# An attention step whose reciprocal row sums are written spread by VectorE and turned by TensorE

## The chip, the cores and the metric

The kernel runs on all 8 cores of one Trainium2 chip, each with its own four of the 32 batch elements to finish; the part that concerns this document is computed by every core for all 32. The metric is the device time in microseconds of the slowest core, as the median of several runs.

## The reference, cut to what matters

Four graph layers follow each other, each with a residual and a layer norm. The change lies in the first, a block of attention over 256 nodes with 4 heads of 32 channels, for 32 batch elements:

```python
xp = jnp.einsum('mn,bnf->bmf', L_norm, x)
h = _layernorm(xp @ Wc + bc, g1, be1)
x1 = jax.nn.relu(h) + x
q = (x1 @ Wq).reshape(B, N, H, hd).transpose(0, 2, 1, 3)      # H = 4, hd = 32
k, v = ...                                                    # the same with Wk, Wv
scores = jnp.einsum('bhnd,bhmd->bhnm', q, k) / np.sqrt(hd)
scores = jnp.where(adjacency[None, None] > 0, scores, -1000000000.0)
attn = jax.nn.softmax(scores, axis=-1)
o = jnp.einsum('bhnm,bhmd->bhnd', attn, v)
o = o.transpose(0, 2, 1, 3).reshape(B, N, D) @ Wo + bo
x2 = _layernorm(x1 + o, g2, be2)
m = gelu(x2 @ W1 + b1) @ W2 + b2
return _layernorm(x2 + m, g3, be3)
```

The softmax divides by the sum of each row of exponentials. In the kernel this division is made late, on the output of the attention.

## The kernel before, in words

Before the loop some matrices are prepared (to about 65 us); after it (from about 460 us) come a batch norm, a second attention and recurrent cells. Between them runs a loop over the 32 batch elements, written as a software pipeline: each engine has an order written out by hand (`ORDER_A`), a list of steps with an offset in batches, and one turn of the list handles two batches. Semaphores tie the engines together; an engine carries out its own list strictly in order.

One batch passes these steps around the change. TensorE (PE) forms the scores of the four heads (step S, L924) in four PSUM banks. VectorE (DVE) adds the mask and takes the negative row maxima (steps S0 to S3, L1333). ScalarE (ACT) takes exponentials and accumulates the row sums `rsum`, of shape 128 rows x 4 heads x 2 halves (L664). PE turns the exponentials (steps P0 to P3, L933) and ACT copies them to `PTs` (L677). DVE takes the reciprocals of the row sums (step rec, L1325) into `rinv`. In step PV (function `PV` of the PE part) PE then fills bank `Ob`: its right half receives the reciprocals, spread over the partitions, by eight small products with the identity (L948), and its left half receives attention times values (L953). ACT copies the right half to `Rs` (L685), DVE multiplies the left half by it (step oT, L1342), and PE goes on with the output projection (step wo, L963 to L965) in the same bank. DVE then takes the statistics (st2, L1275, L1278), POOL the inverse deviation (rs2, L517, L518), and DVE normalises (n2, L1284).

In DVE's list the step rec stands twice a turn: once between st4 and t4 (L1373), u4 (L1384) and S2, and once between z1 (L1309) and u1 (L1293), n2. The step rec waits for the four exponentials of its batch and for step PV of an earlier batch, which read the same buffer of `rinv`; PV waits for rec, and so do the exponentials of a later batch, which overwrite the buffer of `rsum`. In PE's list PV follows S directly in one half of the turn, and follows S and x2t (two transposes, L880) in the other. L1275 also serves st3, which reads what step w2 (L994) of PE leaves.

Of the kernel before, what the change touches and what calls it, by code (L numbers as in the profile page):

```python
# [16 lines left out]
P = 128  # L17
# [3 lines left out]
N = 256  # L21
J = N // P
D = 128
HEADS = 4
HD = D // HEADS
# [85 lines left out]
def wait(eng, s, v):  # L111

    if v > 0:
        eng.wait_ge(s, v)
# [70 lines left out]
def build(nc, t, out):  # L185

    with ExitStack() as ctx:
        def sb(name, shape, dt=F32, scope=ctx):
            return scope.enter_context(nc.sbuf_tensor(name, shape, dt))
# [4 lines left out]
        def sems(prefix, names):  # L194
            return {k: sem(f"{prefix}_{k}") for k in names}
# [9 lines left out]
        ident = sb("ident", [P, P])  # L205
# [65 lines left out]
        sa = ExitStack()  # L271
# [19 lines left out]
        V = [tiles(f"V{i}") for i in range(2)]  # L291
        nmax = sb("nmax", [P, HEADS, J], scope=sa)
        rsum = [sb(f"rsum{i}", [P, HEADS, J], scope=sa) for i in range(2)]
        rinv = [sb(f"rinv{i}", [P, HEADS, J], scope=sa) for i in range(2)]
        Ex = [sb(f"Ex{i}", [P, J, N], scope=sa) for i in range(HEADS)]
        Rs = sb("Rs", [P, N], scope=sa)
        oT = sb("oT", [P, N], scope=sa)
# [34 lines left out]
        Ob, Hb = bank[6], bank[7]  # L332
# [27 lines left out]
        dve = sems("dve", ["e2", "st1", "z1", "e1", "rinv", "oT", "st2", "n2", "st3", "t4", "u4", "st4", "bnH"])  # L360
# [426 lines left out]
        def _(pt):  # L787
# [57 lines left out]
            for k in range(SQUARINGS):  # L845
# [10 lines left out]
                for m in range(J):  # L856
                    bk = (Sb, Pb)[k % 2][m]
                    for c in range(J):
                        mm = pt.matmul(bk[:, 0:N], src[:, c, m * P:(m + 1) * P], src[:, c, :],
                                       start=(c == 0), stop=(c == J - 1))  # L860
# [77 lines left out]
            def PV(b, par):  # L938

                for h in range(HEADS):  # L940
                    pt.wait_ge(act_PT[h], b + 1)
                pt.wait_ge(act["v"], b + 1)
                pt.wait_ge(dve["rinv"], b + 1)

                wait(pt, dve["n2"], b)
                for j in range(J):
                    for h in range(HEADS):
                        pt.matmul(Ob[h * HD:(h + 1) * HD, N + j * P:N + (j + 1) * P],  # L948
                                  rinv[par][:, h, j:j + 1].broadcast_to([P, HD]), ident[:], start=True, stop=True,
                                  skip_group_check=True)  # L950
                for k in range(J):
                    for h in range(HEADS):
                        mm = pt.matmul(Ob[h * HD:(h + 1) * HD, 0:N], V[par][:, k, h * HD:(h + 1) * HD],  # L953
                                       PTs[par][:, k, h, :], start=(k == 0), stop=(k == J - 1),
                                       skip_group_check=True)
                mm.then_inc(pe["PV"], 1)
# [46 lines left out]
            def l1(b, par):  # L1003
                pt.wait_ge(act["agg"], b + 1)
                wait_bank(wb_before[par], WB_FREED, "l1", b)
                for c in range(HC):
                    mm = pt.matmul(Wb[par][:, c * N:(c + 1) * N], V1[:, c * P:(c + 1) * P], aggT[par][:],  # L1007
                                   start=True, stop=True)
                mm.then_inc(pe["l1"], 1)

            steps = {"x1t": x1t, "qk": qk, "v": v, "S": S, "PV": PV, "wo": wo, "x2t": x2t, "w1": w1,
                     "w2": w2, "agg": agg, "l1": l1}
            for h in range(HEADS):
# [134 lines left out]
        def _(d):  # L1148
# [171 lines left out]
            def rec(b, par):  # L1320

                for h in range(HEADS):
                    d.wait_ge(act_exp[h], b + 1)
                wait(d, pe["PV"], b - 1)
                d.reciprocal(rinv[par][:], rsum[par][:]).then_inc(dve["rinv"], 1)  # L1325

            def S(h):
                def step(b, par):
# [65 lines left out]
            def l1(b, par):  # L1394

                if par:
                    d.wait_ge(act["l1"], b + 1)
                    for c in range(HC):
                        e = d.bn_stats(bnH[:, c, b // 2, :], Hall[:, c, b - 1:b + 1, :].rearrange("p b n -> p (b n)"))  # L1399
                        chain(e) if c < HC - 1 else e.then_inc(dve["bnH"], 1)  # L1400

            steps = {"u1": du1, "st1": dst1, "z1": dz1, "e2": de2, "e1": de1, "rec": rec, "oT": PV, "st2": dst2, "n2": dn2, "st3": dst3, "t4": dt4, "u4": du4, "st4": dst4, "bnH": l1}
            for h in range(HEADS):
                steps[f"S{h}"] = S(h)
# [162 lines left out]
```

## Time and profile before

| | |
|---|---|
| median of 3 runs | 614.77 us (614.67 to 614.94) |
| the profiled execution | 615.13 us |
| its span on the slowest core (core 3) | 613.3 us |
| spans of the eight cores | 611.4 to 613.3 us |
| PE busy in the span | 565.3 us |
| DVE busy | 433.2 us |
| ACT busy | 425.5 us |
| POOL busy | 234.4 us |

The profile is of one execution, on its slowest core. The busy time of an engine is the time in which at least one of its instructions runs. PEld is the loading of the stationary operand, beside PE's products. Lines are those of the kernel before. Names of tiles lack their buffer numbers, and all PSUM banks go by the name bank. An fp32 product is recorded as two passes.

### The profile page before, as it was taken

Reading aid. Unit: us, or ns where it says so; the run is one execution under the profiler, and the core shown is the slowest. Engines: PE = TensorE matmul, PEld = TensorE weight load, DVE = VectorE, ACT = ScalarE, POOL = GpSimd, SP = SyncE. Lnnn points to the kernel's source line nnn. Section 1 sums busy time; section 2 is a strip of 40 time slices with the busy share of each in tenths; the row PEclk is TensorE's granted clock in tenths of the full one; section 3 lists DMA queues with packets and bytes.
Section 4 is the critical chain, followed back from the end, with each engine's and each line's share of the span. In section 5 each row is a group of like instructions: output and inputs, shape, how many; then the busy total and the mean of one; then the engine's idle time right before and its main releaser. Section 6 shows DMA issues by size and latency. Waiting matters only on the chain.

```text
span 613.3 us, 14419 instructions; the slowest of 8 cores (611.4 to 613.3 us)
## 1 busy us (share of the span) xinstructions
PE 565.3 (92%) x4610; PEld 460.2 (75%) x4610; DVE 433.2 (71%) x1758; ACT 425.5 (69%) x1163; POOL 234.4 (38%) x461
## 2 busy tenths in 40 slices
PE   4999799999999999999999999999989998999993
PEld 3989798767877777787787787787668645896882
DVE  5531744888888889989989989987766446473446
ACT  1444366878988988988888888888862772727662
POOL 1222343275365375374374374373254004030111
PEclk9999999999999999999999999999999999899987
DMA  8940000011011011011010010000000000000001
GB/s 250 323 124 0 2 2 2 3 35 35 3 36 35 2 37 34 3 37 27 11 36 23 16 36 16 21 3 1 3 1 2 0 0 1 1 2 1 1 0 35
DMA packets 14011, 18.38 MB, mean 30 GB/s; under 512 B 880, under 2 KB 10864, under 8 KB 13296
## 3 DMA queue, kind: packets, MB, share of 16 engines
q1 hardware_dynamic: 13936, 17.46, 9.9%
q8 instruction: 37, 0.61, 0.4%
q14 instruction: 38, 0.31, 0.2%
HBM read 16.94 MB, written 0.52 MB: 28 GB/s over the span
## 4 chain that ended last, share of the span: by engine, by line
PE 53%; DVE 13%; ACT 6%; issue 4%; POOL 2%; POOLq 0%; DVEq 0%; ACTq 0%
PE bank L933 8%; PE bank L924 5%; PE bank L1032 5%; PE bank L1007 4%; PE bank L994 4%; PE bank L1123 4%; PE bank L888 4%; DVE bnH L1399 2%; PE bank L953 2%; PE bank L875 2%; DVE bank L1333 2%; PE bank L965 2%; PE bank L910 2%; PE bank L911 2%; PE bank L880 2%
## 5 line engine op out<-in xcount | busy, mean ns | idle before, releaser
L664 ACT ACTIVATE Ex<-bank,nmax 128x256 f32<-128x256 f32 x256 | 119.4, 480 | 41.9 <-DVE nmax L1333 41.9
L1333 DVE CUSTOM_DVE_ANT_0 bank<-bank,MaskBias 128x256 f32<-128x256 f32 x256 | 101.4, 450 | 23.5 <-PE bank L924 22.6
L677 ACT ACTIVATE PTs<-bank 128x512 f32<-128x512 f32 x128 | 74.0, 625 | 3.0 <-PE bank L933 2.8
L517 POOL TENSOR_TENSOR ve<-mv,eps 128x2 f32<-128x2 f32 x104 | 21.8, 210 | 141.9 <-DVE mv L1278 141.0
L518 POOL TENSOR_TENSOR rs<-ve,nhalf 128x2 f32<-128x2 f32 x104 | 72.8, 700 | 8.1
L933 PE MATMUL bank<-ident,Ex 128*128 128x128 f32 x512 | 71.4, 275 | 1.5 <-ACT Ex L664 1.5
L933 PEld LDWEIGHTS bank<-ident,Ex 128*128 128x128 f32 x512 | 59.2, 140 | 9.2 <-ACT Ex L664 4.7
L664 ACT ACTIVATION_READ_ACCUMULATOR Ex<-bank,nmax 128x1 f32 x256 | 54.0, 211 | 0.0
L1275 DVE BATCH_NORM_STATS2 bn<-bank 128x6 f32<-128x128 f32 x128 | 31.6, 289 | 18.7 <-PE bank L994 13.7
L505 POOL TENSOR_TENSOR Hall<-rows,Yt 128x512 f32<-128x512 f32 x16 | 20.8, 1299 | 55.0 <-ACT Yt L621 55.0
L924 PE MATMUL bank<-QK 32*128 32x256 f32 x512 | 36.7, 399 | 3.3 <-issue 1.6
L888 PE MATMUL bank<-AhT,Xn 128*128 128x256 f32 x128 | 36.2, 405 | 1.7 <-POOL Xn L566 1.7
L994 PE MATMUL bank<-weights,hT 128*128 128x128 f32 x256 | 37.3, 275 | 0.0
L1333 DVE DVE_READ_ACCUMULATOR2_ANT nmax<- 128x1 f32 x256 | 36.0, 141 | 0.0
L1007 PE MATMUL bank<-aggT,weights 128*128 128x256 f32 x128 | 33.9, 388 | 1.5 <-DVE n L1373 0.4
L924 PEld LDWEIGHTS bank<-QK 32*128 32x128 f32 x512 | 23.9, 184 | 14.5 <-issue 14.0
L1284 DVE TENSOR_SCALAR n<-bank,mv,rs 128x128 f32<-128x128 f32 x64 | 23.2, 404 | 16.0 <-POOL rs L518 16.0
L888 PEld LDWEIGHTS bank<-AhT,Xn 128*128 128x128 f32 x128 | 21.7, 189 | 16.4 <-issue 11.5
L994 PEld LDWEIGHTS bank<-weights,hT 128*128 128x128 f32 x256 | 33.8, 192 | 0.1
L983 PE MATMUL bank<-x2T,weights 128*128 128x256 f32 x128 | 33.1, 381 | 0.8 <-DVE x2T L1359 0.8
L953 PE MATMUL bank<-PTs,V 128*32 128x256 f32 x512 | 33.6, 379 | 0.0
L528 POOL TENSOR_TENSOR rs<-ve,nhalf 128x2 f32<-128x2 f32 x32 | 22.2, 695 | 29.0 <-DVE ve L1300 29.0
(244 smaller groups left out, 1426.2 us busy)
## 6 DMA issues: line engine op xcount, KB each, us to landing
Tring<-in_xT SPq DMA_DIRECT2D x16, 256.0 KB, 3.3
Xring<-in_x SPq DMA_DIRECT2D x16, 256.0 KB, 4.3
Hall<-in_xT SPq DMA_DIRECT2D x1, 2048.0 KB, 18.9
weights<-in_weights SPq DMA_DIRECT2D x1, 1152.0 KB, 10.8
Hall<-in_xT SPq DMA_DIRECT2D x1, 1024.0 KB, 13.4
Wih<-in_L_gnn_WihT SPq DMA_DIRECT2D x1, 1024.0 KB, 21.2
Whh<-in_L_gnn_WhhT SPq DMA_DIRECT2D x1, 1024.0 KB, 23.9
Hall<-in_xT SPq DMA_DIRECT2D x1, 768.0 KB, 8.0
```

The lines of the kernel that those rows point to most:

```text
L518: return g.tensor_tensor(out_, tmp, nhalf[:, 0:n_], ALU.pow)
L664: e = a.activation(Ex[h][:, j, :], Hd[h][:, j * N:(j + 1) * N], ACT.Exp, scale=-1.0, bias=nmax[:, h, j:j + 1], accum_out=rsum[par][:, h, j ...
L677: a.activation(PTs[par][:, :, h, :], Hd[h][:].rearrange("p (k n) -> p k n", k=J), ACT.Copy)\
L888: mm = pt.matmul(bk[:, 0:N], lhs[:, c, :], rhs[:, c, :], start=(c == 0), stop=(c == J - 1))
L924: mm = pt.matmul(Hd[h][:, j * N:(j + 1) * N], heads[:, 0, j * P:(j + 1) * P], heads[:, 1, :], start=True, stop=True)
L933: mm = pt.transpose(Hd[h][:, k * N + j * P:k * N + (j + 1) * P], Ex[h][:, j, k * P:(k + 1) * P], ident[:])
L953: mm = pt.matmul(Ob[h * HD:(h + 1) * HD, 0:N], V[par][:, k, h * HD:(h + 1) * HD], PTs[par][:, k, h, :], start=(k == 0), stop=(k == J - 1), ...
L983: mm = pt.matmul(Wb[par][:, c * N:(c + 1) * N], W1[:, c * P:(c + 1) * P], x2T[b % (2 * KEPT)][:], start=True, stop=True)
L994: mm = pt.matmul(Wb[par][:, j * P:(j + 1) * P], hT[b % KEPT][:, c, j * P:(j + 1) * P], W2[:, c, :], start=False, stop=(c == HC - 1), skip_ ...
L1007: mm = pt.matmul(Wb[par][:, c * N:(c + 1) * N], V1[:, c * P:(c + 1) * P], aggT[par][:], start=True, stop=True)
L1275: chain(d.bn_stats(bn[k][:, j, :], u[:, j, :]))
L1333: e = d.tensor_tensor_reduce(o, o, MaskBias[:, j, :], -1.0, LARGEST, ALU.add, ALU.min, nmax[:, h, j:j + 1])
```

## The change

The buffer `rinv` holds every reciprocal 32 times, once for each channel of its head, in an order of half, head, channel: 256 numbers a partition in place of 8. DVE writes it with one reciprocal whose input repeats each row sum 32 times. In PV, two transposes of 128x128, one for each half of the rows, take the place of the eight products that spread the numbers before.

```diff
-        rinv = [sb(f"rinv{i}", [P, HEADS, J], scope=sa) for i in range(2)]
+        rinv = [sb(f"rinv{i}", [P, J, HEADS, HD], scope=sa) for i in range(2)]
...
                 for j in range(J):
-                    for h in range(HEADS):
-                        pt.matmul(Ob[h * HD:(h + 1) * HD, N + j * P:N + (j + 1) * P],
-                                  rinv[par][:, h, j:j + 1].broadcast_to([P, HD]), ident[:], start=True, stop=True,
-                                  skip_group_check=True)
+                    pt.transpose(Ob[:, N + j * P:N + (j + 1) * P], rinv[par][:, j].rearrange("p h d -> p (h d)"),
+                                 ident[:])
...
-                d.reciprocal(rinv[par][:], rsum[par][:]).then_inc(dve["rinv"], 1)
+                sums = rsum[par][:].rearrange("p h j -> p j h").unsqueeze(3)
+                d.reciprocal(rinv[par][:], sums.broadcast_to([P, J, HEADS, HD])).then_inc(dve["rinv"], 1)
```

## Rows read from the trace of the kernel before

**Rows 1.** The page, busy time of each engine, share of the span.

```profile
PE 565.3 (92%) x4610; PEld 460.2 (75%) x4610; DVE 433.2 (71%) x1758; ACT 425.5 (69%) x1163; POOL 234.4 (38%) x461
```

**Rows 2.** One turn of the loop: busy PE, PEld, DVE, ACT, POOL, granted clock, DMA.

```profile
311.80:335.00 23.20, 22.57 (x214) 18.12 (x213) 20.59 (x94) 19.99 (x60) 11.94 (x25) 1.00 0.10 25
```

**Rows 3.** The chain that ended last, within that turn: start, length, what.

```profile
313.74 0.37 PE bank L880 x2
314.11 0.57 PE bank L948 x16
...
317.62 0.22 PE bank L880 x2
...
322.91 0.04 DVE bank L1333
...
326.46 0.29 DVE oT L1342
```

**Rows 4.** DVE's timeline: start, length, instruction, in brackets the idle time before it.

```profile
311.80 0.20 DVE L1325 RECIPROCAL rinv<-rsum 128x8 f32<-128x8 f32 x1
...
313.79 0.43 DVE L1333 CUSTOM_DVE_ANT_0 bank<-bank,MaskBias 128x256 f32<-128x256 f32 x1 [0.63 <-PE bank L924]
...
319.29 0.25 DVE L1278 BATCH_NORM_AGGREGATE mv<-bn 128x2 f32<-128x6 f32 x2
319.45 0.69 DVE L1309 SCALAR_TENSOR_TENSOR z<-u,rs,rows 128x128 f32<-128x128 f32 x2
320.07 0.19 DVE L1325 RECIPROCAL rinv<-rsum 128x8 f32<-128x8 f32 x1
...
321.68 0.73 DVE L1284 TENSOR_SCALAR n<-bank,mv,rs 128x128 f32<-128x128 f32 x2 [0.94 <-POOL rs L518]
...
330.50 0.50 DVE L1275 BATCH_NORM_STATS2 bn<-bank 128x6 f32<-128x128 f32 x2 [0.42 <-PE bank L994]
```

**Rows 5.** DVE's waits from 88 to 452 us: total, times, longest.

```profile
DVE bank L1333 <- PE bank L924: 18.4, 19, 5.5
DVE n L1284 <- POOL rs L518: 14.3, 15, 1.3
DVE bn L1275 <- PE bank L994: 11.3, 15, 1.8
```

**Rows 6.** PE's timeline in the same turn.

```profile
314.04 0.64 PE L948 MATMUL bank<-ident,rinv 128*32 128x128 f32 x16
...
322.78 0.64 PE L948 MATMUL bank<-ident,rinv 128*32 128x128 f32 x16
...
326.79 0.33 PE L963 MATMUL bank<-ident,x1T 128*128 128x128 f32 x1 [0.37 <-DVE oT L1342]
```

**Rows 7.** PE's groups by line and form: busy us, mean ns; idle before.

```profile
L948 PE MATMUL bank<-ident,rinv 128*32 128x128 f32 x512 | 20.6, 278 | 1.2 <-ACT PTs L677 0.7 <-DVE n L1284 0.4
L880 PE MATMUL bank<-ident,n 128*128 128x128 f32 x64 | 13.1, 286 | 0.0
```

**Rows 8.** DVE's groups by line and form: an elementwise product of two sizes.

```profile
L1498 DVE TENSOR_TENSOR ct<-Gt 128x512 f32<-128x512 f32 x2 | 1.4, 692 | 6.4 <-ACT Gt L766 6.4
L1498 DVE TENSOR_TENSOR ct<-Gt 128x128 f32<-128x128 f32 x2 | 0.6, 293 | 0.6 <-ACT Gt L766 0.5
```

**Rows 9.** The reciprocals by line: shortest, median and longest in ns.

```profile
L1325 DVE RECIPROCAL rinv<-rsum x32: 189/198/204, 88.2 to 450.5; 128x8 f32<-128x8 f32 x32
L1466 DVE RECIPROCAL rinv<-rsum x4: 153/155/157, 534.3 to 538.2; 128x2 f32<-128x2 f32 x4
L1166 DVE RECIPROCAL inv<-tot x1: 164/164/164, 8.8 to 8.8; 128x1 f32<-128x1 f32 x1
```

**Rows 10.** POOL's timeline: the start of a run of work, and rs2.

```profile
317.64 0.20 POOL L556 TENSOR_TENSOR nmu<-mv,minus 128x2 f32<-128x2 f32 x1 [2.50 <-DVE mv L1278]
...
320.44 0.36 POOL L517 TENSOR_TENSOR ve<-mv,eps 128x2 f32<-128x2 f32 x1
```

**Rows 11.** DVE's timeline near the start of the loop.

```profile
106.70 0.43 DVE L1333 CUSTOM_DVE_ANT_0 bank<-bank,MaskBias 128x256 f32<-128x256 f32 x1 [3.06 <-PE bank L924]
```

## The prediction

> **What bounds the kernel now.** I read the head of the page first [rows 1]. TensorE (PE) is busy for 92% of the span and VectorE (DVE) for 71%, so the average says that PE is the bound and that DVE has room. The change lives in one stage, though, the loop over batches, and the table of stretches shows that stage alone [rows 2]. One turn of the loop handles two batches and takes 23.2 us (311.8 to 335.0 is one turn). In it PE is busy for 22.6 us and DVE for 20.6 us: 97% and 89%. The reader is to see that DVE has only 2.6 us to spare per turn, 1.3 us per batch.
>
> Next comes the chain that ended last, for one such turn [rows 3]. It stays on PE, back to back, until the score products of the second batch (L924) end at 322.9. There it crosses to DVE, which runs the mask-and-maximum steps (L1333), two statistics and the step oT until 326.75, and only then does PE go on with L963, after 0.37 us of waiting for oT [rows 6]. So the chain is neither engine's alone.
>
> Last I read DVE's own timeline and waits [rows 4, 5]. In one turn there are three idle stretches worth the name: 0.63 us before the first mask step after PE's L924, 0.94 us before n2 (L1284), which waits for POOL's rs2, and 0.42 us before st3 (L1275), which waits for PE's L994. Everything else on DVE stands end to end. The two reciprocals of a turn (311.80 and 320.07) lie right in front of the first two of these waits.
>
> **The change, part by part.** *PE.* It loses eight products a batch, recorded as 16 passes, and gains two transposes. In the chain the 16 passes take 0.57 us [rows 3]. Two transposes of the same 128x128 shape (L880) take 0.22 us behind full-array work and 0.37 us directly behind the 32-row products of L924 [rows 3]; a transpose is one pass, as 64 records for the 64 issues of step x2t show against 512 for 256 [rows 7]. In the first batch of a turn the step PV follows L880, so I take 0.22 and PE saves 0.35 us; in the second it follows L924, so 0.37 and PE saves 0.20 us. That makes 16 x 0.55 = 8.8 us of PE time. None of it is counted as gain: after the first PV the chain's next PE work, the transposes of L933, waits for exponentials that follow the mask steps on DVE, which stand end to end from 313.79; after the second PV, PE already waits for oT [rows 3, 4, 6]. The cover is DVE; if DVE were quick, the 8.8 us would be what PE could give.
>
> *DVE.* The reciprocal keeps its place and its waits, but writes 256 elements a partition where it wrote 8. No row of before shows a reciprocal of more than 8. The two ends are far apart, and this is the number that decides. The lower end is an ordinary elementwise operation: 293 ns at 128 elements, 692 at 512 [rows 8], 1.04 ns an element, so 248 more elements add 0.26 us. The upper end comes from the reciprocals themselves [rows 9]: the longest with 8 elements (204 ns) less the shortest with 2 (153 ns), over 6 elements, is 8.5 ns an element, which adds 2.11 us. Compared like with like they agree better: those that start on an idle DVE take 164 ns with 1 element and up to 204 with 8, 5.7 ns each; those that start under the tail of the instruction ahead, as the one at 320.07 does [rows 4], take 155 with 2 and 189 with 8, 5.7 ns each again. The smallest slope in the same rows is (189 - 157) / 6 = 5.3. I take 5.7 ns, because all these rows are of this operation while the 1.04 is of another: 204 + 248 x 5.7 = 1618 ns, an addition of r = 1.41 us to each of 32 reciprocals, 45.1 us of DVE in all.
>
> On this step the Trainium skill speaks against the change: its page "VectorE: DVE Perf Modes", section "Walkthrough: the 8-slice pipeline in each mode", says that the reciprocal is an iterative divide with a repeat count of 8. With the 0.96 GHz of that page's section "Specifications" this would be 8.3 ns an element and r = 2.07, an estimate from the page, and the sum below would give 652 us. The trace agrees with it in kind, several times the 1.04 ns of an ordinary operation, and the rows above put the size nearer 5.7.
>
> *What the longer reciprocal meets.* Behind it in DVE's queue stand t4 and u4 in the first batch and u1 and n2 in the second. Its own reader, PV on PE, starts 2.24 and 2.71 us after the reciprocal's start [rows 4, 6] (314.04 and 322.78), and the new end is 1.62 us after; PV is not held. Two waits can absorb the addition. The mask step's wait for L924 moves only with PE, so it absorbs up to its size. The wait of n2 is for POOL, whose run of work begins when DVE's st4 is done at 317.6, ahead of the second reciprocal [rows 10]; POOL is then busy without a break up to rs2, so this one absorbs too. The third, for L994, does not: PE runs without a break from L963, which waits for oT, so both sides of that wait are late by the same amount.
>
> The sum, from the waits between 88 and 452 us, where all 32 reciprocals lie [rows 5]. The addition is 32 x 1.41 = 45.1 us. The waits for L924 are 18.4 us in 19. Two of them, 5.5 and 3.06 us at the start of the loop [rows 5, 11], swallow a whole addition each, 2.8 us, and the other 17 hold 18.4 - 8.6 = 9.8 us. The waits of n2 are 14.3 us in 15. What is left is 45.1 - 2.8 - 9.8 - 14.3 = 18.2 us. One turn says the same: 2 x 1.41 - 0.63 - 0.94 = 1.25 us longer, 24.4 us in place of 23.2. As a check, DVE alone needs 20.6 + 2.8 = 23.4 us a turn with no idle time at all, already more than the 23.2 us that a turn takes now.
>
> The profiled execution took 615.13 us with a span of 613.3, against a median of 614.77, so 615.13 + 18.2 = 633.3 for such an execution and, 0.36 less, **633.0 us** for the median. The bounds of the price give, by the same sum (30 r - 24.1), 15.2 us at 5.3 ns and 39.2 us at 8.5 ns: 630.0 and 654.0 us. If half of the 11.3 us of waits for L994 [rows 5] gave way as well, the low end would be 624.4.
>
> **The rivals.** *The reciprocal streams like any other operation.* One element a cycle, r = 0.26 us. Then 0.26 vanishes in waits of 0.63 and 0.94 and nothing is lost. PE's 0.35 us of the first batch can be passed on only where DVE has a gap in the run of steps that follows it, and between 313.79 and 321.68 no idle time is marked on it [rows 4]; with 0.1 us a turn, the least that a mark would show, the kernel comes to 614.77 - 16 x 0.1 = 613.2 us, and the most that PE could give is 614.77 - 8.8 = 606. The change helps below an addition of about 0.8 us, 24.1 / 30, an instruction of 1.0 us or 3.2 ns an element. For it speaks only that the reciprocals' rows are of 1 to 8 elements, far from 256, and differ by less than 0.05 us; against it that both pairs of rows give the same slope.
>
> *Eight steps an element.* A divider that needs eight steps of 1.04 ns [rows 8] for every element would make the instruction 204 + 248 x 8.3 = 2.26 us, r = 2.06, and 30 x 2.06 - 24.1 = 37.7 us: 652 us. The 8.5 of the rows' outer ends allows it, the like-with-like pairs do not.
>
> *The waits do not give way.* If the waits of DVE were round trips that move along with it, all 45.1 us would be added: 660 us. For it: POOL's rs2 does hang on DVE's st2 too. Against: rs2's start at 320.44 is set by POOL's own queue, 0.9 us after st2 ended at 319.54 [rows 4, 10].
>
> **How the numbers follow.** The forecast, a price between 5.3 and 8.5 ns with both waits absorbing, has 0.70, eight steps 0.10, waits that stay 0.08, a streaming reciprocal 0.12. A range of 625 to 655 us holds the first two and leaves out 0.20. A measurement of this kernel can tell 0.2%, 1.2 us, from no change. Of the streaming case, at 613.2, 1.6 us below, I count 0.07 as faster and 0.05 as the same; the rest, 0.88, is slower.
>
> **What would show it.** The reciprocal's mean in the profile after: 1.6 us bears the price out, 0.45 us the first rival, 2.3 us the second. DVE's busy time should rise by about 45 us to 478 and PE's fall by about 9. The wait of n2 for rs2 and the mask step's wait for L924 should all but vanish inside the loop, the wait for L994 should stay near 11 us, PE's wait for oT should grow, and a turn should take 24.4 us. The prediction is wrong if the instruction is near 1.6 us and a turn stays at 23.2, or if n2 still waits for POOL.

## The result and the profile after

The kernel after takes 631.1 us in the median against 615.1 us for the kernel before in the same set, six runs of each: 16.0 us longer, a ratio of 1.027 with a 95% interval of 1.0232 to 1.0307. The forecast was 633.0 us, 18.2 us longer, in a range of 625 to 655. The profiled execution took 631.28 us with a span of 629.5 on core 0, against 615.13 and 613.3 before.

One run of the kernel after (662.6 us, at a granted clock of 0.87 to 0.91 on four cores) is not in the ratio, and in the experiments most executions, of the kernel before too, take some 7 us longer on some cores, whose clock after the loop is lower (about 0.96 in place of 0.99 over the span), so below each time stands as a ratio to the kernel before on the same chip, and beside it the loop stretch, from the first reciprocal's start to the last one's, where the clock stays at 1.00.

The head of the page after, to hold against [rows 1]:

```profile
span 629.5 us, 13523 instructions; the slowest of 8 cores (625.5 to 629.5 us)
PE 565.7 (90%) x4162; PEld 454.4 (72%) x4162; DVE 474.7 (75%) x1758; ACT 424.9 (67%) x1163; POOL 234.0 (37%) x461
```

DVE has 41.5 us more, PE has 448 records less and still the same busy time, and the span is 16.2 us longer. The reciprocals by line (shortest, median, longest in ns, first and last start) answer to [rows 9]:

```profile
L1324 DVE RECIPROCAL rinv<-rsum x32: 1737/1749/1754, 88.9 to 464.7; 128x256 f32<-128x256 f32 x32
```

Their starts mark the loop stretch: 88.2 to 450.5 before, 88.9 to 464.7 after. The table of stretches, with busy time of PE, PEld, DVE, ACT and POOL and, last, granted clock, DMA share and GB/s, has it for the kernel before:

```profile
88.20:450.50 362.30, 349.17 (x3314) 281.02 (x3312) 304.84 (x1375) 307.67 (x896) 177.65 (x356) 1.00 0.08 19
```

and for the kernel after, with one turn of it below, to hold against [rows 2]:

```profile
88.90:464.70 375.80, 347.29 (x2879) 273.87 (x2878) 347.06 (x1374) 307.57 (x896) 177.13 (x356) 1.00 0.07 18
...
320.06:344.20 24.14, 22.42 (x185) 17.67 (x185) 23.19 (x92) 19.98 (x59) 11.88 (x25) 1.00 0.09 23
```

The loop stretch is 13.5 us longer. Of the other 2.7 us of the span, 0.7 lie ahead of the stretch (88.9 for 88.2) and 2.0 behind it, where the last reciprocal itself, 1.55 us longer, still runs. From core to core the spans of one execution differ by more than such remainders (625.5 to 629.5 us), so nothing is read into the rest. Inside, DVE's idle time falls from 57.5 to 28.7 us. A turn takes 24.14 us for 23.20, and DVE's idle time in it falls from 2.61 to 0.95 us. What is left of DVE's waits between 88 and 468 us (total, times, longest; [rows 5]):

```profile
DVE bn L1273 <- PE bank L992: 11.3, 15, 1.8
DVE bank L1332 <- PE bank L924: 5.7, 4, 3.0
DVE r1T L1315 <- PE bank L880: 1.9, 2, 1.7
```

The wait of n2 for POOL's rs2 is gone (14.3 us before), the mask step's wait for the scores has fallen from 18.4 us in 19 to 5.7 in 4, and the wait for the product of w2 (L992 now) stands at 11.3 us as it did. DVE's timeline of one turn, its first and its second reciprocal, shows why ([rows 4]):

```profile
320.30 1.75 DVE L1324 RECIPROCAL rinv<-rsum 128x256 f32<-128x256 f32 x1
321.96 0.51 DVE L1372 SCALAR_TENSOR_TENSOR n<-bank,mv,rows 128x128 f32<-128x128 f32 x2
322.51 0.66 DVE L1383 SCALAR_TENSOR_TENSOR u<-n,rs,xb 128x128 f32<-128x128 f32 x2
323.09 0.42 DVE L1332 CUSTOM_DVE_ANT_0 bank<-bank,MaskBias 128x256 f32<-128x256 f32 x1
...
329.35 1.74 DVE L1324 RECIPROCAL rinv<-rsum 128x256 f32<-128x256 f32 x1
331.01 0.38 DVE L1291 SCALAR_TENSOR_TENSOR u<-Hall,cs 128x256 f32<-128x256 f32 x1
331.32 0.72 DVE L1282 TENSOR_SCALAR n<-bank,mv,rs 128x128 f32<-128x128 f32 x2
...
332.17 0.28 DVE L1298 CUSTOM_DVE_ANT_0 sq<-u 128x128 f32<-128x128 f32 x1
332.38 0.42 DVE L1332 CUSTOM_DVE_ANT_0 bank<-bank,MaskBias 128x256 f32<-128x256 f32 x1
```

No idle time is marked in either run of steps. From a reciprocal's start to the next mask step it takes 323.09 - 320.30 = 2.79 us in the first half, where it took 313.79 - 311.80 = 1.99 [rows 4], and 332.38 - 329.35 = 3.03 in the second, where it took 322.91 - 320.07 = 2.84 [rows 3, 4]. So 0.80 + 0.19 = 0.99 us a turn is left of two additions of 1.55 us. Fourteen such turns, without the one whose two additions vanish in the long waits at the start, come to 13.9 us, near the 13.5 measured.

The chain of waits through the second half of this turn (start, length, what) runs through the reciprocal now, where before it came over PE:

```profile
328.04 0.51 DVE bn L1273 x2
...
329.35 1.39 DVE rinv L1324
...
331.01 0.38 DVE u L1291
331.39 0.40 DVE n L1282 x2
...
335.91 0.29 DVE oT L1341
336.25 0.33 PE bank L961
```

On PE the groups by line and form (busy us, mean ns, idle before) show the two transposes in place of the eight products [rows 7], and beside them two groups whose code did not change:

```profile
L933 PE MATMUL bank<-ident,Ex 128*128 128x128 f32 x512 | 72.5, 275 | 4.6 <-ACT Ex L664 4.6
L951 PE MATMUL bank<-PTs,V 128*32 128x256 f32 x512 | 34.3, 385 | 0.0
L947 PE MATMUL bank<-ident,rinv 128*128 128x128 f32 x64 | 12.9, 283 | 3.4 <-DVE rinv L1324 2.1 <-DVE n L1282 0.7
```

The spreading costs 12.9 us in place of 20.6. PE's waits in the loop, from 88 to 464.5 us, have grown in exchange:

```profile
PE bank L888 <- DVE x2T L1358: 10.0, 14, 0.8
PE bank L961 <- DVE oT L1341: 5.7, 12, 0.5
PE bank L933 <- ACT Ex L664: 4.6, 17, 0.7
```

Before, PE waited 4.1 us in 11 for oT and 1.5 us in 3 for Ex, and no wait of L888 for x2T is among its larger ones: PE is now the engine that is kept waiting.

### The profile page after: what moved, and what is told of

It reads as the page before. It is cut to its first block, busy times and chain, and to the rows that moved or that the text cites. A ratio compares the mean times of both kernels' runs of the same rounds, so it can differ in the third digit from the quotient of the medians.

```text
span 629.5 us, 13523 instructions; the slowest of 8 cores (625.5 to 629.5 us)
## 1 busy us (share of the span) xinstructions
PE 565.7 (90%) x4162; PEld 454.4 (72%) x4162; DVE 474.7 (75%) x1758; ACT 424.9 (67%) x1163; POOL 234.0 (37%) x461
## 4 chain that ended last, share of the span: by engine, by line
PE 40%; DVE 25%; issue 17%; ACT 9%; POOL 8%; DVEq 0%; POOLq 0%; ACTq 0%
PE bank L1030 4%; PE bank L859 4%; PE bank L828 4%; ACT Ex L664 4%; DVE bn L1273 3%; PE bank L1121 3%; DVE rinv L1324 3%; PE bank L963 2%; POOL rs L518 2%; PE bank L992 2%; DVE bank L1332 2%; DVE bnH L1398 2%; PE bank L933 2%; PE bank L888 2%; PE bank L815 2%
## 5 line engine op out<-in xcount | busy, mean ns | idle before, releaser
L933 PE MATMUL bank<-ident,Ex 128*128 128x128 f32 x512 | 72.5, 275 | 4.6 <-ACT Ex L664 4.6
L517 POOL TENSOR_TENSOR ve<-mv,eps 128x2 f32<-128x2 f32 x104 | 20.2, 194 | 141.0 <-DVE mv L1276 140.2
L933 PEld LDWEIGHTS bank<-ident,Ex 128*128 128x128 f32 x512 | 59.3, 141 | 13.3 <-ACT Ex L664 8.9
L1324 DVE RECIPROCAL rinv<-rsum 128x256 f32<-128x256 f32 x32 | 55.9, 1746 | 0.7 <-ACT Ex L664 0.4
L888 PE MATMUL bank<-AhT,Xn 128*128 128x256 f32 x128 | 36.6, 409 | 10.8 <-DVE x2T L1358 10.0
L888 PEld LDWEIGHTS bank<-AhT,Xn 128*128 128x128 f32 x128 | 22.2, 193 | 25.8 <-issue 22.6
L924 PE MATMUL bank<-QK 32*128 32x256 f32 x512 | 36.7, 399 | 3.1 <-issue 1.6
L992 PE MATMUL bank<-weights,hT 128*128 128x128 f32 x256 | 37.3, 275 | 0.0
L1332 DVE DVE_READ_ACCUMULATOR2_ANT nmax<- 128x1 f32 x256 | 34.5, 135 | 0.0
L924 PEld LDWEIGHTS bank<-QK 32*128 32x128 f32 x512 | 23.9, 184 | 14.3 <-issue 13.8
L992 PEld LDWEIGHTS bank<-weights,hT 128*128 128x128 f32 x256 | 33.8, 192 | 0.1
## 6 DMA issues: line engine op xcount, KB each, us to landing
Hall<-in_xT SPq DMA_DIRECT2D x1, 1024.0 KB, 14.3
```

The lines of the kernel that those rows point to most:

```text
L888: mm = pt.matmul(bk[:, 0:N], lhs[:, c, :], rhs[:, c, :], start=(c == 0), stop=(c == J - 1))
L924: mm = pt.matmul(Hd[h][:, j * N:(j + 1) * N], heads[:, 0, j * P:(j + 1) * P], heads[:, 1, :], start=True, stop=True)
L933: mm = pt.transpose(Hd[h][:, k * N + j * P:k * N + (j + 1) * P], Ex[h][:, j, k * P:(k + 1) * P], ident[:])
L992: mm = pt.matmul(Wb[par][:, j * P:(j + 1) * P], hT[b % KEPT][:, c, j * P:(j + 1) * P], W2[:, c, :], start=False, stop=(c == HC - 1), skip_ ...
L1324: d.reciprocal(rinv[par][:], sums.broadcast_to([P, J, HEADS, HD])).then_inc(dve["rinv"], 1)
L1332: e = d.tensor_tensor_reduce(o, o, MaskBias[:, j, :], -1.0, LARGEST, ALU.add, ALU.min, nmax[:, h, j:j + 1])
```

## The experiments

The theory under test, A in the expectations, is the prediction's: DVE pays for every element of the reciprocal, two waits take part of it, and PE's saving lies off the path. Its rivals put the loss into the transposes (B), let PE's saving count in full (C), let the loss be in proportion to the addition (D), or give the turn one common store of slack, wherever the addition lies (E).

**The reciprocal alone.** DVE writes 256 elements, and PE keeps its eight products, which read the first copy of each number.

```diff
-        rinv = [sb(f"rinv{i}", [P, HEADS, J], scope=sa) for i in range(2)]
+        rinv = [sb(f"rinv{i}", [P, J, HEADS, HD], scope=sa) for i in range(2)]
...
-                                  rinv[par][:, h, j:j + 1].broadcast_to([P, HD]), ident[:], start=True, stop=True,
+                                  rinv[par][:, j, h, 0:1].broadcast_to([P, HD]), ident[:], start=True, stop=True,
...
-                d.reciprocal(rinv[par][:], rsum[par][:]).then_inc(dve["rinv"], 1)
+                sums = rsum[par][:].rearrange("p h j -> p j h").unsqueeze(3)
+                d.reciprocal(rinv[par][:], sums.broadcast_to([P, J, HEADS, HD])).then_inc(dve["rinv"], 1)
```

> DVE's half of the change alone: the reciprocal writes 256 elements, and the eight products stay and read one of the 32 copies of each. Theory A (the lengthened reciprocal on DVE sets the new time, PE's saving lies off the path): the same 631 us as the changed kernel, within 1.5 us, and a turn of two batches near 24.1 us. Rival B (part of the time comes from PE, through the transposes and the changes between the 32-row products, full-array work and the 32-column products): near 615 to 625 us. Rival C (PE's saving of 8.8 us was worth its size and hid part of DVE's loss): near 640 us.

The ratio is 1.0269 (1.0252 to 1.0286). The stretch table of this kernel:

```profile
89.00:465.30 376.30, 351.68 (x3314) 282.39 (x3312) 347.26 (x1374) 307.52 (x896) 177.23 (x356) 1.00 0.07 19
```

376.3 us, as in the kernel after (375.8), and DVE's waits for L924 and L994 are 5.7 us in 4 and 11.3 in 15, the same as there. The reciprocal alone makes the whole loss; the transposes neither add to it nor give any of it back beyond the 0.5 us between the two stretches.

**The transposes alone.** PE turns two constant tiles of ones; the division by the row sums is left out, and the reciprocal is the old one.

```diff
-                    for h in range(HEADS):
-                        pt.matmul(Ob[h * HD:(h + 1) * HD, N + j * P:N + (j + 1) * P],
-                                  rinv[par][:, h, j:j + 1].broadcast_to([P, HD]), ident[:], start=True, stop=True,
-                                  skip_group_check=True)
+                    pt.transpose(Ob[:, N + j * P:N + (j + 1) * P], ones[:], ident[:])
```

> PE's half of the change alone: two transposes of a constant tile of ones in place of the eight products, DVE as before. The division by the row sums is left out. Theory A (PE's 8.8 us lie off the path): 613.5 to 615 us. Rival C (PE is the bound of the loop): 606 us. If the changes between kinds of array work cost something on the path: over 616 us.

The ratio is 0.9993 (0.9967 to 1.0019). The stretch table, and DVE's waits from 88 to 464 us, are:

```profile
89.20:451.10 361.90, 345.82 (x2880) 273.80 (x2878) 304.97 (x1374) 308.23 (x896) 177.93 (x356) 1.00 0.07 19
```

```profile
DVE bank L1330 <- PE bank L924: 18.3, 19, 5.5
```

PE's busy time in the loop falls by 3.35 us and the loop by 0.4, with the mask step's wait unchanged. PE's saving was off the path: beside the old reciprocal, 0.4 us of the 8.8 counted comes out.

**Half the width.** 16 copies a head, 128 elements, otherwise as in the first experiment.

```diff
-                d.reciprocal(rinv[par][:], rsum[par][:]).then_inc(dve["rinv"], 1)
+                sums = rsum[par][:].rearrange("p h j -> p j h").unsqueeze(3)
+                d.reciprocal(rinv[par][:], sums.broadcast_to([P, J, HEADS, HD // 2])).then_inc(dve["rinv"], 1)
```

> As the run with DVE's half alone, but the reciprocal writes 16 copies a head, 128 elements a partition. At the 6.25 ns an element that the changed kernel shows, it lasts 0.95 us, an addition of 0.75 us to each of 32. Theory A (the waits of 0.63 and 0.94 us behind the two reciprocals of a turn absorb an addition up to their size): 615 to 618 us. Rival D (the loss is in proportion to the addition, as where the waits move along with DVE): half of the changed kernel's 16 us, so 623 us, and 639 us if nothing is absorbed.

The ratio is 1.0052 (1.0039 to 1.0066), about 3 us, of which the loop stretch has 1.1 (363.4 for 362.3) and the last reciprocal, behind the stretch, 0.75. The reciprocals by line, DVE's waits, and a first reciprocal with its mask step:

```profile
L1326 DVE RECIPROCAL rinv<-rsum x32: 939/950/954, 88.8 to 452.2; 128x128 f32<-128x128 f32 x32
```

```profile
DVE bank L1334 <- PE bank L924: 11.6, 15, 4.8
...
DVE n L1284 <- POOL rs L518: 6.4, 14, 1.9
```

```profile
313.10 0.95 DVE L1326 RECIPROCAL rinv<-rsum 128x128 f32<-128x128 f32 x1
...
315.08 0.43 DVE L1334 CUSTOM_DVE_ANT_0 bank<-bank,MaskBias 128x256 f32<-128x256 f32 x1
```

Half the addition, 0.75 us, costs one twelfth of the loop's loss, not half: the two waits have shrunk by 6.8 and 7.9 us and swallowed most of it. In the turn shown nothing is lost: from the first reciprocal to its mask step it takes 1.98 us, where it took 1.99 before, and from the second (298.18) to its own (301.02) 2.84, as before. Between the eighth and the 25th reciprocal the kernel loses less than 0.1 us; the 1.1 us lie near the loop's two ends. At the first place the marked wait of 0.63 us is gone; at the second 0.21 us of the 0.94 are left. The loss has a threshold, and it lies between additions of 0.75 and 1.55 us.

**Double the width.** 64 copies a head, 512 elements (`2 * HD` in the same two lines).

> As the run with DVE's half alone, but 64 copies a head, 512 elements a partition. At 6.25 ns an element the reciprocal lasts 3.35 us, 1.60 us longer than in the changed kernel. Theory A (all waits that can absorb are used up at 256 elements, DVE alone sets the turn): every further nanosecond is added whole, 32 x 1.60 = 51 us over the changed kernel, 48 to 52 between the first and the last reciprocal, time near 682 us. If some other resource shares the bound, or slack is still left: clearly less than 48.

The ratio is 1.106 (1.0951 to 1.1169), 685.6 us. The reciprocals by line and the stretch table:

```profile
L1326 DVE RECIPROCAL rinv<-rsum x32: 3339/3348/3354, 89.8 to 511.3; 128x512 f32<-128x512 f32 x32
```

```profile
89.80:511.30 421.50, 352.79 (x3313) 283.34 (x3312) 394.93 (x1375) 307.79 (x896) 176.46 (x356) 1.00 0.06 17
```

From 256 to 512 elements an instruction grows by 1.60 us and the loop by 421.5 - 376.3 = 45.2 us, or 28 times that: past the threshold nearly every reciprocal counts in full. It is under the 48 to 52 that were expected, since the mask step's wait had 3.3 us left to give (5.7 to 2.4 us in this kernel). Three widths also settle the price: (3348 - 950) / 384 = 6.24 ns an element.

**Which of the two.** Only the first reciprocal of a turn is wide (odd batches, `WIDE = 1`), then only the second (even batches, `WIDE = 0`).

```diff
+        WIDE = 1
+        rinv = [sb(f"rinv{i}", [P, J, HEADS, HD if i == WIDE else 1], scope=sa) for i in range(2)]
...
+                if par == WIDE:
+                    sums = sums.broadcast_to([P, J, HEADS, HD])
+                d.reciprocal(rinv[par][:], sums).then_inc(dve["rinv"], 1)
```

> The products stay; only the first reciprocal of each turn of the loop (odd batches, the one in front of t4, u4 and the mask step that waits for the scores) writes 256 elements, the other 8. The addition is 1.55 us in 16 places. Theory A (each wait absorbs what lies right in front of it, and the wait of n2 moves along with this reciprocal, because POOL's run ahead of it begins at st4): 1.55 - 0.63 = 0.9 us a turn, somewhat less with the small effects seen in the changed kernel, so 10 to 14 us more between the first and the last reciprocal. Theory E (the turn has one common store of slack, 2.1 us, wherever the addition lies): 0 to 1 us more. If nothing were absorbed: 25 us more.

> The mirror of the run with the first one long: only the second reciprocal of each turn (even batches, the one in front of u1 and n2) writes 256 elements. Theory A (the wait of 0.94 us of n2 for POOL absorbs it): 1.55 - 0.94 = 0.6 us a turn, less some 0.2 of small effects, so 5 to 9 us more between the first and the last reciprocal; this run and its mirror together give the 13.6 us of the changed kernel or slightly more. Theory E (one common store of slack): 0 to 1 us more. If nothing were absorbed: 25 us more.

With the first wide the ratio is 1.0157 (1.0096 to 1.0218) and the loop stretch 374.3 us, 12.0 more than before, in the middle of what A expects (10 to 14). Its reciprocals by line, its timeline of DVE around a wide one, and its waits:

```profile
L1329 DVE RECIPROCAL rinv<-rsum x32: 189/972/1753, 88.8 to 463.1; 128x8 f32<-128x8 f32 x16, 128x256 f32<-128x256 f32 x16
```

```profile
319.31 1.75 DVE L1329 RECIPROCAL rinv<-rsum 128x256 f32<-128x256 f32 x1
...
322.11 0.42 DVE L1337 CUSTOM_DVE_ANT_0 bank<-bank,MaskBias 128x256 f32<-128x256 f32 x1
```

```profile
DVE n L1285 <- POOL rs L519: 14.4, 15, 1.3
DVE bn L1276 <- PE bank L995: 11.3, 15, 1.8
DVE bank L1337 <- PE bank L925: 9.4, 5, 5.5
```

With the second wide it is 1.0092 (1.0051 to 1.0134) and 364.4 us, 2.1 more, where A expected 5 to 9: too much. The ratios, about 10 and 6 us, hold what lies outside the loop as well; the stretch is what is compared. The reciprocals of the second kernel, its timeline and one of its waits:

```profile
L1329 DVE RECIPROCAL rinv<-rsum x32: 192/972/1753, 88.9 to 453.4; 128x256 f32<-128x256 f32 x16, 128x8 f32<-128x8 f32 x16
```

```profile
298.92 1.74 DVE L1329 RECIPROCAL rinv<-rsum 128x256 f32<-128x256 f32 x1
300.58 0.38 DVE L1294 SCALAR_TENSOR_TENSOR u<-Hall,cs 128x256 f32<-128x256 f32 x1
300.89 0.72 DVE L1285 TENSOR_SCALAR n<-bank,mv,rs 128x128 f32<-128x128 f32 x2
...
301.94 0.42 DVE L1337 CUSTOM_DVE_ANT_0 bank<-bank,MaskBias 128x256 f32<-128x256 f32 x1
```

```profile
DVE bank L1337 <- PE bank L925: 14.6, 18, 3.1
```

The first takes 2.80 us to its mask step, 0.81 more than before; the second 3.02, only 0.18 more. Each kernel also leaves most of the wait that the other uses up: with the first wide, n2 still waits 14.4 us, and with the second wide the mask step still waits 14.6 us in 18. The two losses add up, 12.0 + 2.1 = 14.1 for the 13.5 of the change, so the two places work apart from each other, and about six sevenths of the loss come from the first. Theory E, which gave each of the two kernels 0 to 1 us, is refuted by the first.

**The small reciprocal and a copy.** DVE takes the reciprocal of 8 numbers and then copies them out to 256; PE has its two transposes.

```diff
-                d.reciprocal(rinv[par][:], rsum[par][:]).then_inc(dve["rinv"], 1)
+                link(d.reciprocal(r8[:], rsum[par][:]))
+                one = r8[:].rearrange("p h j -> p j h").unsqueeze(3)
+                d.tensor_copy(rinv[par][:], one.broadcast_to([P, J, HEADS, HD])).then_inc(dve["rinv"], 1)
```

> The change with the spreading done by another instruction: DVE takes the reciprocal of 8 elements as before and then copies it to 256, PE turns two tiles as in the changed kernel. Theory A (the time was lost to the price of the reciprocal for each element, not to the 256 elements as such or to the transposes): the copy lasts 0.2 to 0.45 us, the whole addition stays under the waits of 0.63 and 0.94 us, 613.5 to 616 us. Rival B (the transposes or the wider tile cost the time): near 631 us. Rival C: 606 us.

Its groups by line on DVE:

```profile
L1326 DVE COPY rinv<-r 128x256 f32<-128x256 f32 x32 | 10.4, 325 | 1.1
L1324 DVE RECIPROCAL r<-rsum 128x8 f32<-128x8 f32 x32 | 6.3, 197 | 0.4 <-ACT Ex L665 0.4
```

The loop stretch is 362.3 us, that of the kernel before. The ratio is 0.9949 (0.9907 to 0.9991); with the stretch unchanged and the smallest times of the two kernels at 615.1 and 615.3 us, I read no gain into it. The same 256 elements and the same transposes cost nothing in this loop when the copy makes them, an addition of 0.33 us instead of 1.55. No version tried beats the kernel before.

## Why the prediction came out as it did

**The bound and the place.** The prediction put the loss on DVE within the loop and PE's saving off the path. The first two experiments show both.

**The price.** This term was too small. 5.7 ns an element and 1618 ns stood against 6.24 ns, a median of 1749 ns and an addition of 1.55 us for 1.41. The slope came from instructions that differ by 7 elements and 40 ns. With 1.55 the formula of the prediction would have given 30 x 1.55 - 24.1 = 22.4 us, so the forecast of 18.2 is near the 16.0 partly because a second term erred the other way.

**What the waits take.** Over the loop the two named waits gave what they were counted at: 18.4 - 5.7 = 12.7 us of waiting for L924 where 2.8 + 9.8 were counted, and all 14.3 of n2. The step that failed is the one that let a turn's addition reach the path in full beyond them, 2 x 1.41 - 0.63 - 0.94 = 1.25 us; with the measured 1.55 it gives 1.53, where 0.94 was measured. Three things in the timelines were not in it. Steps that follow each other without a wait overlap by 0.07 to 0.08 us (323.09 against the end of u4 at 323.17, 331.32 against u1's end at 331.39), so a wait that vanishes gives its marked size and that overlap: 0.71 and 1.01 us. A third, unmarked gap of 0.09 us lay ahead of the mask step at 322.91, and gave 0.16 in the same way. And u1 behind the second reciprocal became 0.18 us shorter (0.56 to 0.38 us), t4 and u4 behind the first 0.04 together. In the kernel before, u1 and that gap stand so:

```profile
320.18 0.56 DVE L1293 SCALAR_TENSOR_TENSOR u<-Hall,cs 128x256 f32<-128x256 f32 x1
...
322.74 0.08 DVE L1300 DVE_READ_ACCUMULATOR2_ANT ve<- 128x1 f32 x1
322.91 0.43 DVE L1333 CUSTOM_DVE_ANT_0 bank<-bank,MaskBias 128x256 f32<-128x256 f32 x1
```

That makes 3.10 - 0.22 - 0.71 - 1.01 - 0.16 = 1.00 us a turn, where 0.99 was measured to the mask steps and 0.94 over the turn. These terms are read from the two timelines that they add up to, so that sum alone proves little; other kernels bear them out. The second reciprocal alone should cost 1.55 - 0.18 - 1.01 - 0.16 = 0.20 us a turn, and 0.18 was measured. At half the width the first place should lose 0.75 - 0.04 - 0.71 = 0, and it loses nothing. DVE's busy time tells the same: a turn has 2.60 us more of it (20.59 to 23.19) for additions of 3.10, and the span 41.5 us for 32 x 1.55 = 49.6, where the prediction said about 45.

**The third wait.** It was said not to give way and stayed at 11.3 us in 15, in the change, with the reciprocal alone and with either of the two wide.

**PE.** Its busy time was to fall by about 9 us and did not fall (565.3 to 565.7). In the loop stretch it fell by 1.9 us (349.17 to 347.29), ahead of it it rose by 0.9 and behind it by 1.4. The products' own group fell by 7.7 us, near the 8.8 counted; but L933 and the products with V, unchanged in code, rose by 1.1 and 0.7 us. That leaves some 4 us of the group's fall that the busy time of the loop does not show, and some 2 us with the transposes alone; why stays open. The wait for oT grew as said, by 1.6 us; the larger new one, 10.0 us for x2T, was not foreseen. PV was held only once, in the last batch, for 2.1 us.

**The rivals.** The streaming reciprocal (0.45 us) and the eight steps (2.3 us) fall by the 1.75 us of the instruction. With the eight steps of the Trainium skill, page "VectorE: DVE Perf Modes", section "Walkthrough: the 8-slice pipeline in each mode", an element would have taken 8.3 ns at the 0.96 GHz of its section "Specifications", an estimate from the page. The three widths give 6.24 ns, so here the measurement decides. The waits that do not give way (45.1 us) fall by n2's wait, which is gone, and by the half-wide reciprocal, which is nearly free.

## What to carry to other kernels

Price an added instruction at its own size before the place is weighed: a slope from a few small instances was 9% low, and this reciprocal is paid for every element written, at 6.24 ns, so here it belongs on the 8 numbers and the spreading in a copy (0.33 us added against 1.55 for the same 256 elements). Then measure the slack at each place by itself, from the instruction's start to the next step that another engine released: two equal additions in one turn cost 0.80 and 0.19 us, and what a wait swallows is its idle mark and a little more, since steps that follow without a wait overlap.

## What was not expected of the hardware

The reciprocal's time is a straight line from 8 to 512 elements: 6.24 ns each and about 150 ns fixed gives 200 ns at 8 elements (198 measured) and 1747 at 256 (1749), six steps of the 1.04 ns of an ordinary element [rows 8].

The same step u1 (128x256) has a record of 0.56 us behind a reciprocal of 0.19, of 0.47 us behind the copy of 0.32, and of 0.38 us behind reciprocals of 0.94, 1.74 and 3.34 us. What makes it longer behind a short instruction was not tried and stays open; it is worth 0.18 us a turn here.
